# Product-key attention: VectorE's steps spread over other slots, and two of four mixes copied by ScalarE

## The edit

The mask of the attention's scores and their maximum become one fused instruction per sequence, four in slot 5, in the place of one wide addition there and one wide maximum in slot 6. The row choice, of two parts, gets three, in slots 6, 7 and 8. The three copies that make two of the four mixes go from VectorE's slot 8 to ScalarE's slot 9. VectorE's factor and row weights move from slot 8 to 11, both first top-8 searches to slot 9, the strikes to 10 and 11, the second searches to 12 and 14. ScalarE scales the rows at the end of its slot, and GpSimd's sum of rows no longer waits for the next row weights.

```diff
@@ dve_chosen_rows
+        elif part == 1:
+            self.link(v, v.tensor_tensor(m.chosen[:], m.chosen[:], spread(m.row_numbers[:], 1, TOPK), ALU.mult))
         else:
-            self.link(v, v.tensor_tensor(m.chosen[:], m.chosen[:], spread(m.row_numbers[:], 1, TOPK), ALU.mult))
@@ pool_sum_rows
-        pool.wait_ge(s["rows_chosen"], 2 * u + 2)
+        pool.wait_ge(s["rows_chosen"], 2 * u + 1)
@@ dve_split, dve_mixes -> act_more_mixes
-        self.link(v, last)
-
-    def dve_mixes(self, v):
-        m, s = self.m, self.s
+        last.then_inc(s["two_mixes_split"], 1)
+
+    def act_more_mixes(self, a, k):
+        m, s = self.m, self.s
+        a.wait_ge(s["two_mixes_split"], k)
+        if k > 1:
+            a.wait_ge(s["mixes_in_psum"], 2 * (k - 1))
         dense = slice(0, DENSE)
-        v.tensor_copy(m.split16[:, 2:4, dense, 0:KEYS], m.split16[:, 0:2, dense, 0:KEYS])
-        v.tensor_copy(m.split16[:, 2, dense, KEYS:2 * KEYS], m.split16[:, 1, dense, KEYS:2 * KEYS])
-        v.tensor_copy(m.split16[:, 3, dense, KEYS:2 * KEYS], m.split16[:, 0, dense, KEYS:2 * KEYS]).then_inc(s["scores_split"], 1)
+        a.copy(m.split16[:, 2:4, dense, 0:KEYS], m.split16[:, 0:2, dense, 0:KEYS])
+        a.copy(m.split16[:, 2, dense, KEYS:2 * KEYS], m.split16[:, 1, dense, KEYS:2 * KEYS])
+        a.copy(m.split16[:, 3, dense, KEYS:2 * KEYS], m.split16[:, 0, dense, KEYS:2 * KEYS]).then_inc(s["scores_split"], 1)
@@ dve_masked, dve_attention_max
-        v.tensor_tensor(m.msk[:].rearrange("p (b t) -> p b t", b=GS), m.ps[:, 7, :].rearrange("p (b t) -> p b t", b=GS),
-                        spread(m.w["causal"], 1, GS), ALU.add).then_inc(s["masked"], 1)
-
-    def dve_attention_max(self, v, k):
-        m, s = self.m, self.s
-        v.wait_ge(s["masked"], k)
-        self.link(v, v.tensor_reduce(m.amax[:], m.msk[:].rearrange("p (b t) -> p b t", b=GS), AX.X, ALU.max))
+        for b in range(GS):
+            at = slice(b * T, (b + 1) * T)
+            last = v.tensor_tensor_reduce(m.msk[:, at], m.ps[:, 7, at], m.w["causal"], 1.0, LOWEST, ALU.add, ALU.max,
+                                          m.amax[:, b:b + 1])
+        self.link(v, last)
         v.tensor_scalar(m.amax[:], m.amax[:], -F ** -0.5, None, ALU.mult).then_inc(s["attn_max"], 1)
@@ some_units, ScalarE
                     lay.act_exp(a, u, p)
-                    if p < TOPK // 2:
-                        lay.act_scale_rows(a, u, 2 * p)
...
                     if p in (7, 8):
                         lay.act_attention(a, k, p - 7)
+                    if p < TOPK // 2:
+                        lay.act_scale_rows(a, u, 2 * p)
+                    if p == 9:
+                        lay.act_more_mixes(a, k)
@@ some_units, VectorE
                     if p == 6:
-                        lay.dve_attention_max(v, k)
                         lay.dve_less_threshold(v, other)
                         lay.dve_chosen_rows(v, k, 0)
                     if p == 7:
                         lay.dve_split(v, k, other)
+                        lay.dve_chosen_rows(v, k, 1)
                     if p == 8:
-                        lay.dve_chosen_rows(v, k, 1)
-                        lay.dve_mixes(v)
+                        lay.dve_chosen_rows(v, k, 2)
+                    if p == 9:
+                        lay.dve_first8(v, k, u % 2, 0)
+                        lay.dve_first8(v, k, u % 2, 1)
+                    if p in (10, 11):
+                        lay.dve_strike8(v, u % 2, p - 10)
+                    if p == 11:
                         lay.dve_factor(v, k)
                         lay.dve_row_weights(v, k)
-                    if p in (9, 10):
-                        lay.dve_first8(v, k, u % 2, p - 9)
                     if p == 12:
                         lay.dve_key_numbers(v, u % 2, 0)
-                    if p in (11, 12):
-                        lay.dve_strike8(v, u % 2, p - 11)
...
-                    if p in (14, 15):
-                        lay.dve_second8(v, p - 14)
+                    if p in (12, 14):
+                        lay.dve_second8(v, int(p == 14))
```

More of the change, by code:

```diff
@@ L1573 @@
              "probs_turned", "probs_copied", "out", "out_added", "dve", "output_weights", "rows_chosen", "rows_summed",
-             "rows_sum_turned", "rows_added", "rows_scaled") + tuple(f"row_{r}_gathered" for r in range(TOPK))
+             "rows_sum_turned", "two_mixes_split", "rows_added", "rows_scaled") + tuple(f"row_{r}_gathered" for r in range(TOPK))
     def __init__(self, m, groups, heads):
@@ L2038, in _ @@
             lay.act_exp16(a, 1)
+            lay.act_more_mixes(a, 1)
             lay.act_mixes(a, 1, 0, 0)
@@ L2064, in _ @@
                 lay.dve_places(v, second)
-            for part in range(2):
+            for part in range(3):
                 lay.dve_chosen_rows(v, 1, part)
@@ L2252, in _ @@
             lay.dve_masked(v, 1)
-            lay.dve_attention_max(v, 1)
             lay.dve_out(v, 1, lay.groups - 1)
```

## The program it belongs to

```python
q = (x @ Wq_pk).reshape(b, n, P, HEADS, DIM_KEY).transpose(2, 0, 1, 3, 4)
sim = jnp.einsum('pbnhd,pkhd->pbnhk', q, pk_keys)
scores, idx = jax.lax.top_k(sim, PK_TOPK)                       # 16 of 64, two lists
...
score = (scores[0][..., :, None] + scores[1][..., None, :]).reshape(...)
final_scores, pk_idx = jax.lax.top_k(score, FINAL_TOPK)         # 16 of 256 sums
final_scores = jax.nn.softmax(final_scores, axis=-1)
...
k = jnp.einsum('bnhk,bnhkd->bnhd', kv_scores, keys_table[ind])
v = jnp.einsum('bnhk,bnhkd->bnhd', kv_scores, values_table[ind])
sim = jnp.where(causal, jnp.einsum('bihd,bjhd->bhij', q, k), neg)
attn = jax.nn.softmax(sim, axis=-1)
```

## Baseline

| what | us |
|---|---|
| median of 3 runs | 4195.88 |
| the profiled execution's own time | 4198.76 |
| its span in the trace | 4197.0 |
| TensorE busy, whole span | 3588.5 (86%) |
| VectorE busy, whole span | 3244.5 (77%) |
| ScalarE busy, whole span | 2212.0 (53%) |
| GpSimd busy, whole span | 1423.2 (34%) |
| ScalarE's wait for gathered rows, 2,500 to 3,700 us | 70.3 |
| TensorE's sums waiting for `wts`, same stretch | 81.1 |
| GpSimd's sum of rows waiting for the row weights, same stretch | 314.3 |

### Profiler output for the unedited kernel

The page is one execution under the profiler, slowest core; times in us unless marked ns, Lnnn a source line. Parts: engine busy times, 40 slices in busy tenths (PEclk is TensorE's granted clock), DMA queues, the critical chain, the costliest instruction groups (busy, mean ns, idle before and its releaser), DMA issues. The chain is left out here.

```text
span 4197.0 us, 58179 instructions
## 1 busy us (share of the span) xinstructions
PE 3588.5 (86%) x17882; PEld 2205.3 (53%) x17882; DVE 3244.5 (77%) x10431; ACT 2212.0 (53%) x4733; POOL 1423.2 (34%) x1565
## 2 busy tenths in 40 slices
PE   3688889797979898499999799999799998789896
PEld 2455555555555555355555455555455555455554
DVE  5475757666666666499999799899799998799996
ACT  3334334434343432266666566666566666566664
POOL 0000000000000000255556456665466565465664
PEclk9878889797979788799999899999899999999998
DMA  4000000000000000111111011111111111111112
GB/s 123 7 1 7 1 7 1 7 1 7 1 8 1 8 1 7 37 46 34 35 55 35 24 55 35 35 53 33 28 55 33 53 34 33 51 34 32 54 34 38
DMA packets 56666, 120.35 MB, mean 29 GB/s; under 512 B 27520, under 2 KB 35968, under 8 KB 53888
## 3 DMA queue, kind: packets, MB, share of 16 engines
q0 software_dynamic: 33280, 68.22, 6.5%
q1 hardware_dynamic: 22896, 46.15, 3.6%
q10 hardware_dynamic: 144, 1.82, 0.1%
HBM read 115.06 MB, written 1.05 MB: 28 GB/s over the span
## 5 line engine op out<-in xcount | busy, mean ns | idle before, releaser
L1652 PE MATMUL ps<-wts,table 128*128 128x384 f32 x4096 | 1535.3, 499 | 0.0
L1726 ACT ACTIVATE exps<-ps,shift 128x768 f32<-128x768 f32 x1024 | 916.6, 897 | 684.5 <-PE ps L1638 634.3
L1770 DVE SCALAR_TENSOR_TENSOR wts<-ps,exps 128x768 f32<-128x768 f32 x1024 | 980.1, 957 | 232.2 <-ACT exps L1726 66.6
L1881 POOL DMA_INDIRECT gathered<-table_rows_dram,rows x1040 | 997.4, 959 | 333.9 <-issue 320.5
L1652 PEld LDWEIGHTS ps<-wts,table 128*128 128x128 f32 x4096 | 772.5, 195 | 355.1 <-issue 27.6
L1638 PE MATMUL ps<-mixes,sel 128*128 128x384 f16 x2048 | 519.5, 337 | 231.0 <-DVE wts L1770 163.6
L2423 POOL IOTA order<- 128x54 int32 x1 | 0.2, 166 | 1731.5 <-PEq L2407 1731.5
L1906 POOL TENSOR_TENSOR gathered<-gathered 128x1024 f32<-128x1024 f32 (+2 forms) x192 | 278.6, 1451 | 636.1 <-DVE row_weights L1869 626.0
L1090 PE MATMUL ps<-path,tree_w 128*128 128x512 f16 x2040 | 488.4, 391 | 1.5 <-ACT path L1216 1.1
L1892 ACT ACTIVATE gathered<-gathered,row_weights 128x128 f32<-128x128 f32 x1024 | 374.5, 394 | 144.6 <-DMA gathered<-table_rows_dram,rows 142.8
L1638 PEld LDWEIGHTS ps<-mixes,sel 128*128 128x128 f16 x2048 | 166.0, 101 | 507.4 <-DVE wts L1770 324.9
(11 more groups left out here) (301 smaller groups left out, 5622.1 us busy)
## 6 DMA issues: line engine op xcount, KB each, us to landing
table<-table_dram SPq DMA_DIRECT2D x9, 2048.0 KB
gathered<-table_rows_dram,rows POOLq DMA_INDIRECT x1040, 2.5
front<-head_dram SPq DMA_DIRECT2D x66, 128.0 KB, 2.1
path<-tree_w_dram SPq DMA_DIRECT2D x16, 512.0 KB, 8.3
room<-win_dram SPq DMA_DIRECT2D x9, 640.0 KB, 3.9
path<-wide_dram SPq DMA_DIRECT2D x1, 1920.0 KB, 12.3
packed<-pack_dram ACTq DMA_DIRECT2D x1, 1774.0 KB, 12.5
wo<-head_dram SPq DMA_DIRECT2D x64, 16.0 KB
```

The costliest lines, as they stand in the source:

```text
L1652: pe.matmul(m.ps[:, 4 + u % 2, 0:NDENSE], m.table[:, table, c * 128:(c + 1) * 128], m.wts[:, (u * CHUNKS + c) % RING, :], start=c == 0, st ...
L1726: a.activation(m.exps[:, at, :], m.ps[:, at, 0:NDENSE], ACT.Exp, bias=m.shift[:, 0:1]).then_inc(s["exp"], 1)
L1770: v.scalar_tensor_tensor(m.wts[:, at, :], m.ps[:, sums, 0:NDENSE], 0.0, m.exps[:, sums, :], ALU.is_ge, ALU.mult).then_inc(s["weights"], 1)
L1881: pool.indirect_dma_start(m.gathered[:, place, r, :], None, m.dram["table_rows"], bass.IndirectOffsetOnAxis(m.rows[:, r:r + 1], 0)).then_i ...
```

## Measured

New time over old: 0.9712, so faster.

The changed kernel takes 4073.77 us (median of 4 runs, 4070.7 to 4077.91), against 4195.72 for the kernel before in the same comparison: a ratio of 0.9712, 95% interval 0.9695 to 0.9728, 122 us less. The profiled execution took 4070.7 us, its span 4068.7.

The account below looks back on a forecast made before the run. TensorE and VectorE were taken as about equally loaded, with VectorE's nearly back-to-back work counting until TensorE's floor. Removed work, 0.6 to 0.8 us, plus 0.4 for evening gave 1.1 us times 64, 70 us: 4,125 us, range 4,070 to 4,175.

Parts of the forecast that it names:

- the evening's 0.4 us a unit: Product-key stage: spreading breaks VectorE's 4.23 us slot into slots of 2 to 3 us, gaining 0.4 us a unit.
- VectorE's removed work: Product-key units: copies leaving VectorE (0.43 us) and fused mask and maximum (0.2 to 0.4) save 0.6 to 0.8 us.
- the forecast of 0.9 to 1.1 for the new form: Attention's mask and maximum on VectorE: four fused steps of 128 columns take 0.9 to 1.1 us, saving 0.2 to 0.4.
- ScalarE had the room: ScalarE, busy 24.3 of a unit's 37.5 us, takes about 1.0 us of copies, with two slots before the transposes.
- The other side: Fused steps take two passes, ScalarE's copies delay the next pair: 0.5 us a unit net, 4,228 us; slower 0.06.
- The waits for gathered rows: ScalarE's waits, 2.2 us a unit, shrink because VectorE chooses the rows some 1.5 us sooner.

## Review

### Why the prediction had the direction right and the gain too small

The forecast was 4,125 us, 70 us less; measured were 122 us less, at the low edge of the range. It split the gain into less work for VectorE, 0.6 to 0.8 us in each of the 64 units, and 0.4 us for spreading that work more evenly. A unit has 16 slots, each from one step of VectorE's weights to the next, and took 36.33 us before, loop boundaries left out.

**The main cause of the measured outcome is the even spread, and half of its worth or more is TensorE's clock.** The kernel before with VectorE's new slots and GpSimd's earlier start alone, the mixes' copies ahead of the rows and the same 3,243 us of VectorE work, took 4128.22 us against 4199.11 for the kernel before in the same comparison: 71 of the 122 us. GpSimd's earlier start was not taken apart from the new slots. Before, VectorE's slot 8 was 4.24 us long; TensorE stood idle for 2.00 us at its end, and in about half of the units its granted clock then fell to 0.50, 1.2 GHz, for 3.4 us, in which four products took 2.77 us instead of 1.45. Units with such a stretch took 37.08 us, the others 35.44. With the new slots there is none left, and a unit takes 35.25 us, close to the units of before that kept their clock.

**That the lowered clock is a cost of its own was shown by filling the idle time.** With 20 short matmuls there, and VectorE and ScalarE as before, 34 of the 35 stretches went, and the kernel took 4160.83 us against 4199.11, 38 us less, though slot 8 stayed at 4.24 us. It gained less than the new slots; ScalarE's wait for gathered rows rose there from 70.3 to 111.5 us in 1,200, and fell to 57.8 with the new slots. How the 71 us divide between the clock and the rest is known no closer: 38 us is what the kernel gained with the falls filled away, and (36.33 - 35.44) x 63 = 56 us is what the units without a fall suggest.

The Trainium skill, "TensorE: Matmul & The Clock Gate", section "What's actually happening", says that this clock follows how busy TensorE has been of late; the trace agrees, as filling the idle time removed 34 falls of 35.

**The step that failed is the evening's 0.4 us a unit.** It was sized as a part of TensorE's idle time, with TensorE's speed taken as fixed. Measured, the new slots alone gave 36.33 - 35.25 = 1.08 us a unit. The clock stood in the trace before: it gives a mean of 0.95 between 2,500 and 3,100 us, against 0.98 after the change, and windows of 1 us show the 0.50 behind slot 8.

**VectorE's removed work was sized well.** 0.6 to 0.8 us a unit were forecast. By starts in the timeline the copies took 0.43 us, and mask and maximum went from 1.31 to 0.96 us, inside the forecast of 0.9 to 1.1 for the new form: 0.78 us together. From the new slots alone to the changed kernel a unit lost 35.25 - 34.37 = 0.88 us, which holds ScalarE's new order as well. With the copies of the mixes put back on VectorE, in a place where GpSimd doesn't disturb them, the kernel took 4109.93 us against 4199.11; by its ratio of 0.979 and the changed kernel's 0.9712 the copies' move is worth 33 us, 0.52 us a unit. The fused mask and maximum with ScalarE's new order, not taken apart from each other, are the step from 4128.22 to 4109.93 us, 18 us. The three parts, 71, 18 and 33 us, add up to the 122.

**ScalarE had the room, as forecast.** Its three copies are done within about 1 us and stand where it would have waited: in 60 of the 64 units it is idle behind them until TensorE's next sums are there, over all 0.45 us in the mean. **The other side did not come:** a fused step takes 284 ns, not two passes, and slots 9 and 10 are no longer with the copies on ScalarE than without them (2.14 and 1.77 us).

**The waits for gathered rows fell, but not by the step that was forecast.** They went from 70.3 us in 32 units to 31.5 in 34, and the forecast put this down to rows chosen 1.5 us sooner. Counted from a unit's first weights, the step that completes the rows began at 20.88 us before and at 20.15 after, 0.7 us sooner. With the new slots alone it was 21.04 us, no sooner than before, and the waits in 1,200 us were 57.8; with the fused mask and ScalarE's new order added, the copies still on VectorE, they were 25.0. So most of the fall came with these two, and which of them did it was not tried.

**Not foreseen was that the copies' move and GpSimd's earlier start belong together.** The diff lets GpSimd add up the gathered rows as soon as the next rows are chosen, where it had waited for the row weights, behind VectorE's whole block. With the copies left on VectorE behind the rows, the third took 2357 ns in the mean instead of 209, as long as GpSimd's first addition (2341 ns), and the kernel took 4244.66 us; with the same copies ahead of the rows 4109.93. For the same reason the new slots alone, with the copies behind the rows, made the kernel slower than before: 4272.96 us against 4192.48. With VectorE's old slots in the changed kernel a product of four elements took 2135 ns instead of 163, and the kernel 4261.84 us. The changed kernel avoids both: the copies are on ScalarE, and factor and row weights come three slots later.

### What to carry to other kernels

Look at TensorE's granted clock stage by stage before pricing idle time: here units with a fall of the clock behind a wait of 2 us took 1.6 us longer than units without one, and units of two lengths, 35.4 and 37.1 us, were the sign. Then try evening out the longest block of the engine that feeds TensorE, as well as taking work away from it: here the first gave 71 us and the second, with ScalarE's new order, 51. When a wait between VectorE and GpSimd is loosened, see which VectorE instructions now start beside GpSimd's, and put the exposed ones ahead of the release or on ScalarE.

### What the runs showed of the hardware

A VectorE instruction issued just behind the start of a GpSimd addition of two SBUF operands can be held for the whole of it: the float16 copy of 192 columns 2357 ns instead of 209, the product of 4 elements 2135 instead of 163, in all 64 units. Others that ran beside the same additions were not held: in the changed kernel VectorE's weights (`wts`), which read PSUM and SBUF, took 0.95 us beside the first addition, and the searches 1.24 us for eight.

The Trainium skill, "SBUF — State Buffer", section "Who interferes with whom", says that a VectorE instruction in a 2-port mode (which copies can enter), or with two SBUF inputs against a GpSimd instruction that reads SBUF, contends for one pair of ports, and that whoever comes second waits for the whole instruction of the first. The traces agree as to GpSimd's first addition: the held copy and the held product ended with it to within 0.1 us, and the product has two SBUF inputs, while `wts` has one. They don't for every GpSimd instruction that reads SBUF: in the changed kernel the same product started during GpSimd's scaling of a 128x128 tile, with one SBUF input, in 60 units and took 162 ns there, as far as GpSimd's spans, which are rough, can tell.

TensorE's clock did not fall in every unit: in the kernel before, TensorE had 2.0 us of idle time between 3,004 and 3,008 us, in the slot 8 that began at 3,002 us, and kept 1.00; in the next unit, behind the same 2.0 us, it fell to 0.50. What decides between them was not tried.
